# A graph-network kernel: nodes without edges handled by an extra row of counts and operand, own terms on ScalarE, other PSUM banks

## What was changed

- The mask `has_edge` and everything that makes, applies or waits for it is gone. In its place columns 626 and 627 of the one-hot tiles are both 1, so that the last row block of `counts` has the degree in row 126 and in row 127. ScalarE copies that block with a scale and a bias for each row, so that row 126 becomes relu(1 - degree), which is 1 for a node without edges, and the other rows stay what they are. Row 126 of the operand `u_hi` is set to -2^120 once, at the start on VectorE, and that of `u_lo` to 0. The last product of each sum runs over 127 rows, and relu sets such a node to 0.
- The own terms of layers 1 and 2 are read from PSUM by ScalarE, with the bias added, instead of VectorE; `own_ready` now frees their banks.
- Banks: the fifth turned block goes to bank 3, the heads of layer 2 to 4, 5, 6, 7, 0, the groups s to 1-4, agg to 5, 6, 7, 0, y to 1-4.
- In layers 1 and 2 the sums of the first half of the nodes are opened and closed before those of the second half are opened, with one branch for each half instead of one for both.

```diff
@@ -57,7 +57,8 @@
 RING = 36
 PAIRS = (PER + 1) // 2
 OH = (NB - 1) * BLK + P
-IDS, DEGREE = 626, 126
+IDS, EDGELESS, DEGREE = 626, 126, 127
+PENALTY = -2.0 ** 120
 EPS = 1e-5
 
 FULL = 112
...
@@ -224,8 +225,11 @@
         scale = sb("scale", [P, KF], F32)
         shift = sb("shift", [P, NB], F32)
         h0_t = sb("h0_t", [P, KF, NODES_E], F32)
-        u_hi = sb("u_hi", [BLK, NB, D], F32R)
-        u_lo = sb("u_lo", [BLK, NB, D], F32R)
+        u_hi = sb("u_hi", [P, NB, D], F32R)
+        u_lo = sb("u_lo", [P, NB, D], F32R)
+        edgeless_row = sb("edgeless_row", [P, 1], F32)
+        row_sign = sb("row_sign", [P, 1], F32)
+        penalty = sb("penalty", [P, 1], F32)
         own = sb("own", [P, KF, NODES_E], F32)
 
         RAW = 3
...
@@ -331,8 +335,8 @@
         u_hi_ready = sem("u_hi_ready")
         u_lo_ready = sem("u_lo_ready")
         own_ready = sem("own_ready")
-        own_masked = sem("own_masked")
-        has_edge_ready = sem("has_edge_ready")
+        row_signs_ready = sem("row_signs_ready")
+        penalty_ready = sem("penalty_ready")
         counts_bounded = sem("counts_bounded")
         count_rows_ready = sem("count_rows_ready")
         z_read = sem("z_read")
...
@@ -384,24 +388,25 @@
         groups.plan([("u", 0, 4)], u_lo_ready, 5, banks=(7,))
         groups.plan([("own", 0, q) for q in range(4)], own_ready, 1, banks=(5, 6, 7, 5))
         groups.plan(["dev"], flag_ready, 1, banks=(6,))
-        groups.plan([("cnt", 0)], has_edge_ready, 1, banks=(6,))
-        groups.plan([("cnt", 1)], has_edge_ready, 2, banks=(7,))
+        groups.plan([("cnt", 0)], counts_bounded, 2, banks=(6,))
+        groups.plan([("cnt", 1)], counts_bounded, 2, banks=(7,))
         groups.plan([("z", 0, 0), ("z", 0, 1)], z_read, 1, banks=(0, 1))
-        groups.plan([("cnt", 2)], has_edge_ready, 3, banks=(5,))
+        groups.plan([("cnt", 2)], counts_bounded, 3, banks=(5,))
         groups.plan([("z", 0, 2), ("z", 0, 3)], z_read, 3, banks=(2, 3))
         groups.plan([("head", 0, b) for b in range(NB)], x1_added, 1, banks=(4, 6, 7, 0, 1))
         wt_reads = 1
         for l in range(1, LAYERS):
             groups.plan([("u", l, b) for b in range(NB)], u_lo_ready, NB * l + 1,
                         banks=(5, 2, 3, 4, 6) if l == 1 else (5, 6, 7, 4, 0))
-            groups.plan([("own", l, q) for q in range(4)], own_masked, 4 * l + 1, banks=(7, 5, 4, 6))
-            groups.plan([("wt", i) for i in WT_TURNS[l]], weights_t_lo, wt_reads, banks=(7, 5, 4, 6, 7))
+            groups.plan([("own", l, q) for q in range(4)], own_ready, 4 * l + 1, banks=(7, 5, 4, 6))
+            groups.plan([("wt", i) for i in WT_TURNS[l]], weights_t_lo, wt_reads, banks=(7, 5, 4, 6, 3))
             wt_reads += len(WT_TURNS[l])
             groups.plan([("z", l, q) for q in range(4)], z_read, 4 * l + 1, banks=range(4))
-            groups.plan([("head", l, b) for b in range(NB)], x1_added, NB * l + 1, banks=(0, 1, 4, 2, 3))
-        groups.plan([("s", q) for q in range(4)], s_lo_ready, 1, banks=range(4))
-        groups.plan([("agg", q) for q in range(4)], y_ready, 1, banks=range(4, 8))
-        groups.plan([("y", i) for i in range(len(Y_GROUPS))], out_ready, 1, banks=range(4))
+            groups.plan([("head", l, b) for b in range(NB)], x1_added, NB * l + 1,
+                        banks=(0, 1, 4, 2, 3) if l == 1 else (4, 5, 6, 7, 0))
+        groups.plan([("s", q) for q in range(4)], s_lo_ready, 1, banks=range(1, 5))
+        groups.plan([("agg", q) for q in range(4)], y_ready, 1, banks=(5, 6, 7, 0))
+        groups.plan([("y", i) for i in range(len(Y_GROUPS))], out_ready, 1, banks=range(1, 5))
 
 
         def last_half(t):
...
@@ -467,6 +472,8 @@
             pool.wait_ge(padding_ready, 1)
             pool.affine_select(out=degree_f[:, :], in_=degree_f[:, :], compare_op=ALU.not_equal, fill=1.0,
                                base=-DEGREE, pattern=[[0, P]], channel_multiplier=1).then_inc(constants_ready, 1)
+            pool.affine_select(out=edgeless_row[:, :], in_=edgeless_row[:, :], compare_op=ALU.not_equal, fill=1.0,
+                               base=-EDGELESS, pattern=[[0, 1]], channel_multiplier=1).then_inc(constants_ready, 1)
 
             def low_part(n_hi, lo, source, hi):
 
...
@@ -480,24 +487,13 @@
                 pool.tensor_tensor(part[:, :, 0, :], part[:, :, 0, :], part[:, :, 1, :],
                                    ALU.add).then_inc(weights_summed, 1)
 
-            def mask_own_0(h):
-
-                a, e = HALVES[h]
-                pool.wait_ge(has_edge_ready, 2 + h)
-                for f in range(KF):
-                    pool.wait_ge(own_ready, KF * h + f + 1)
-                    pool.tensor_tensor(own[:, f, a:e], own[:, f, a:e], has_edge[:, a:e],
-                                       ALU.mult).then_inc(own_masked, 1)
-
             pool.wait_ge(src_hot_vector, TILES - len(SCALAR_TILES))
             for r in EARLY_SUMS:
                 sum_weights(r)
             low_part(HI_WF1, wf1[1][:, :, :], raw[0][:, 0:KF, :], wf1[0][:, :, :])
-            mask_own_0(0)
             pool.wait_ge(block_built, NB * NB)
             pool.memset(weights_hi[:, :, NODES:NODES_E].bitcast(F32), 0.0)
             pool.memset(weights_lo[:, :, NODES:NODES_E].bitcast(F32), 0.0).then_inc(weights_padded, 1)
-            mask_own_0(1)
             pool.wait_ge(u_lo_ready, NB + 1)
             low_part(HI_WB2, wb[2][1][:, :, :], raw[2][:, KF:2 * KF, :], wb[2][0][:, :, :])
             low_part(HI_WD2, wd[2][1][:, :, :], raw[2][:, 0:KF, :], wd[2][0][:, :, :])
...
@@ -514,8 +510,9 @@
 
             dve.memset(zeros_bf[:, :], 0.0)
             dve.memset(degree_f[:, :], 0.0)
-            dve.memset(src_hot[:, :, IDS:IDS + 1], 1.0)
-            dve.memset(src_hot[:, :, IDS + 1:OH], 0.0)
+            dve.memset(edgeless_row[:, :], 0.0)
+            dve.memset(src_hot[:, :, IDS:OH], 1.0)
+            dve.memset(u_lo[:, NB - 1, :].bitcast(F32), 0.0)
             dve.memset(rel[:, :, PER:2 * PAIRS], -2.0 * WINDOW)
             dve.memset(weight_parts[:, :, :, PER:2 * PAIRS], 0.0)
             dve.memset(eps[:, :], EPS)
...
@@ -526,6 +523,11 @@
                 run = list(run)
                 last = dve.memset(scales[:, run[0]:run[-1] + 1], 0.5 / half)
             last.then_inc(padding_ready, 1)
+            dve.wait_ge(constants_ready, 5)
+            dve.tensor_scalar(row_sign[:, :], edgeless_row[:, :], -2.0, 1.0, ALU.mult, ALU.add).then_inc(row_signs_ready, 1)
+            step.add(dve.tensor_scalar(penalty[:, :], edgeless_row[:, :], PENALTY, None, ALU.mult))
+            step.wait()
+            dve.tensor_copy(u_hi[:, NB - 1, :], penalty[:, :].to_broadcast([P, D])).then_inc(penalty_ready, 1)
             dve.wait_ge(edges_loaded, 32)
             dve.tensor_copy(edge_rows[:, 0:2, :], edge_rows_i[:, :, :]).then_inc(edge_rows_ready, 1)
             stds = [0]
...
@@ -650,20 +652,13 @@
                 a, e = COUNT_COLS[i]
                 return groups.bank[("cnt", i)][:, 0:e - a], slice(a, e)
 
-            def inverse_rows(i, mask=True):
+            def inverse_rows(i):
 
                 c, cols = counts_of(i)
                 groups.wait_filled(dve, ("cnt", i))
                 dve.tensor_scalar(inv_count[:, cols], c, 1.0, None, ALU.max).then_inc(counts_bounded, 1)
-                if mask:
-                    edge_rows_of(i)
                 dve.wait_ge(counts_bounded, i + 1)
                 dve.reciprocal(inv_count[:, cols], inv_count[:, cols]).then_inc(count_rows_ready, 1)
-
-            def edge_rows_of(i):
-
-                c, cols = counts_of(i)
-                dve.tensor_scalar(has_edge[:, cols], c, 1.0, None, ALU.min).then_inc(has_edge_ready, 1)
 
             def add_head(l, b):
 
...
@@ -760,22 +761,10 @@
                 p, lo = turned(i, weights_lo)
                 dve.tensor_tensor(lo, p, turned(i, weights_hi)[1].bitcast(F32), ALU.subtract).then_inc(weights_t_lo, 1)
 
-            def own_term(l, q):
-                f, h = QUADS[q]
-                a, e = HALVES[h]
-                groups.wait_filled(dve, ("own", l, q))
-                if l == 1 and q == 0:
-                    dve.wait_ge(has_edge_ready, len(COUNT_COLS))
-                dve.scalar_tensor_tensor(out=own[:, f, a:e], in0=groups.bank[("own", l, q)][:, 0:e - a],
-                                         scalar=vecs[:, KF * l + f:KF * l + f + 1], in1=has_edge[:, a:e],
-                                         op0=ALU.add, op1=ALU.mult).then_inc(own_masked, 1)
-
             for l in range(LAYERS):
                 if l >= 1:
                     for b in range(NB):
                         low_rows(("u", l, b), b, NB * l + b + 1)
-                    for q in range(4):
-                        own_term(l, q)
                     for i in WT_TURNS[l]:
                         turned_low(i)
                 if l == LAYERS - 1:
...
@@ -990,16 +979,23 @@
                 g = NB * r + s
                 act.wait_ge(block_built, g + 1)
```

(51 more changed lines are left out.)

## The computation

```python
h = relu(layernorm(x))
for W, b in ((W0, b0), (W1, b1), (W2, b2)):
    # m = [h[dst], h[src] - h[dst]] @ W + b ; mean over the edges of each dst
    s = segment_sum(m, dst); cnt = segment_sum(1, dst)
    h = relu(s / maximum(cnt, 1)); xs.append(h)
x1 = x + concatenate(xs) @ Wf + bf
h = relu(layernorm(x1)) @ W
agg = segment_sum(edge_weight * h[dst], src) + bias
y = relu(batchnorm(agg) * gamma + beta)
out = x1 + y
```

## Baseline

| | |
|---|---|
| median of 3 runs | 114.09 us (113.9 to 114.38) |
| profiled execution, its own time | 114.17 us |
| span of its profile | 112.4 us |
| busy: PE, DVE, ACT, POOL | 100.6, 92.5, 57.4, 19.8 us |
| PE busy, from 58 to 76 us | 18.00 us of 18.00 |
| PE busy, from 76 to 94 us | 17.14 us of 18.00 |
| PE busy, from 94 us to the end | 13.88 us |
| granted clock up to 94 us, and after | 1.00, 0.95 |

### Its profile

One profiled execution on the slowest core, in us unless ns is written; L12 is line 12 of the kernel. 1 busy time (PEld: TensorE's weight loads), 2 busy tenths in 40 slices (PEclk: granted clock), 3 DMA queues, 4 the chain that ended last, 5 costly groups with the idle time before them and its releaser, 6 DMA issues.

```text
span 112.4 us, 2688 instructions
## 1 busy us (share of the span) xinstructions
PE 100.6 (89%) x1040; PEld 92.4 (82%) x1040; DVE 92.5 (82%) x266; ACT 57.4 (51%) x143; POOL 19.8 (18%) x27
## 2 busy tenths in 40 slices
PE   0398999799999999999899999998999998999930
PEld 0335898687998899989899999997999997999720
DVE  2399999999999999999986699767989989437950
ACT  2497999997897690312807035506233145141630
POOL 7100000000000099410093700660000000000000
PEclk9999999999999999999999999999999999999997
DMA  1867810000200000000153000000000000000044
GB/s 42 239 207 181 281 34 0 0 6 3 92 7 0 6 9 6 0 0 3 14 172 99 0 0 0 0 6 0 0 6 0 0 0 0 0 0 6 0 109 121
DMA packets 5401, 4.63 MB, mean 41 GB/s; under 512 B 555, under 2 KB 5386, under 8 KB 5386
## 3 DMA queue, kind: packets, MB, share of 16 engines
q1 hardware_dynamic: 4460, 3.68, 11.5%
q10 hardware_dynamic: 926, 0.75, 2.4%
HBM read 3.79 MB, written 0.64 MB: 39 GB/s over the span
## 4 chain that ended last, share of the span: by engine, by line
PE 36%; issue 24%; DVE 21%; ACT 7%; POOL 5%; DMA 3%; DVEq 0%; SPq 0%; POOLq 0%; ACTq 0%
PE bank L1125 8%; PE bank L1127 7%; PE bank L1126 7%; PE bank L1375 7%; DMA edge_rows_i<-in_dst_dram 3%; DVE stats L534 3%; DVE pre L741 3%; DVE x_in L674 2%; POOL parts L480 2%; POOL own L489 2%; PE bank L1415 2%; PE bank L1188 2%; DVE h_lo L751 2%; DVE pre L745 1%; PE bank L1275 1%
## 5 line engine op out<-in xcount | busy, mean ns | idle before, releaser
L581 DVE TENSOR_SCALAR src_hot<-node_id,edge_cols 125x626 f16<-125x626 f16 x77 | 23.5, 380 | 0.0
L1275 PEld LDWEIGHTS bank<-dst_hot,src_hot 125*128 125x128 f16 x505 | 19.0, 98 | 3.3 <-DVE src_hot L581 1.7
L1275 PE MATMUL bank<-dst_hot,src_hot 125*128 125x84 f16 (+6 forms) x505 | 20.4, 195 | 1.4 <-DVE src_hot L581 0.9
L1375 PE MATMUL bank<-counts,u_lo 125*128 125x312 f32 (+1 forms) x60 | 16.3, 308 | 0.0
L1051 ACT ACTIVATE h_hi<-pre 128x312 fp32r<-128x312 f32 (+1 forms) x12 | 5.6, 466 | 18.1 <-DVE pre L745 18.1
L480 POOL TENSOR_TENSOR parts<-parts 125x625 f32<-125x625 f32 x5 | 6.4, 1297 | 43.1 <-DVE src_hot L581 35.9
L1375 PE MATMUL bank<-counts,u_hi 125*128 125x312 f32 (+1 forms) x48 | 14.0, 307 | 0.0
L1375 PEld LDWEIGHTS bank<-counts,u_lo 125*128 125x128 f32 x60 | 10.9, 189 | 0.0
L994 ACT ACTIVATE parts<-bank 125x250 f32<-125x250 f32 x25 | 10.2, 411 | 0.0
L1375 PEld LDWEIGHTS bank<-counts,u_hi 125*128 125x128 f32 x48 | 9.1, 189 | 0.0
L918 ACT ACTIVATE counts<-bank 125x125 fp32r<-125x125 f32 (+1 forms) x25 | 7.4, 297 | 2.0 <-PE bank L1275 2.0
(11 more groups left out here) (143 smaller groups left out, 252.8 us busy)
## 6 DMA issues: line engine op xcount, KB each, us to landing
raw<-in_L_gnn_W_dram SPq DMA_DIRECT2D x3, 512.0 KB, 6.5
x_in<-in_x_dram ACTq DMA_DIRECT2D x1, 560.0 KB
raw<-in_L_gnn_Wf_dram SPq DMA_DIRECT2D x1, 512.0 KB, 3.8
out_dram<-x_in SPq DMA_DIRECT2D x2, 168.0 KB
wf<-in_L_gnn_Wf_dram SPq DMA_DIRECT2D x1, 256.0 KB, 7.8
raw<-in_L_gnn_Wf_dram SPq DMA_DIRECT2D x1, 256.0 KB, 2.8
raw<-in_L_gnn_W_dram SPq DMA_DIRECT2D x1, 256.0 KB, 3.5
out_dram<-x_in SPq DMA_DIRECT2D x2, 112.0 KB
```

The lines of the kernel that those rows point to most:

```text
L581: dve.tensor_scalar(src_hot[:, t % RING, 0:IDS], node_id[:, 0:IDS], edge_cols[:, 0, t:t + 1], None, ALU.is_equal).then_inc(src_hot_vector, 1)
L1275: return pe.matmul(built[s][:, :, n0:n0 + n], src_hot[:, t % RING, BLK * s:BLK * s + P], dst_hot[:, c, :, j // 2, c0:c0 + n, j % 2], start ...
L1375: ins = pe.matmul(bank[KF * h + f][:, 0:e - a], u[:, k, P * f:P * (f + 1)], counts[0:BLK, k, a:e], start=False, stop=(k == NB - 1 and u is ...
```

## A guess before measuring

TensorE works almost without pause from 58 to 94 us, so only its stops, or the vector chain behind it being late, offer savings. 0.4 + 0.5 + 0.4 - 0.1 - 0.1 = 1.1 us less: 113.0 us, range 112.3 to 113.7.

## On the chip

The kernel now needs 1.6% less time.

The changed kernel takes 112.32 us (112.04 to 112.59, 4 runs) against 114.18 us beside it: a ratio of 0.9835, 95% interval 0.9817 to 0.9853, that is 1.9 us less (0.0165 x 114.18). The sign was right; the size was forecast at 1.1 us.

What follows compares the result with a forecast made beforehand.

Steps and rivals of the forecast that it cites:

- the prices of the three stops: TensorE's waits at layer 1's own terms, the fifth turned block and the last head sum: 0.4, 0.5 and 0.4 us saved.
- VectorE gets ahead at the end of layer 0: End of layer 0: without masking, VectorE reaches the layer-1 weight differences and head sums about 0.9 us sooner.
- What that is worth to TensorE: Start of layer 1: TensorE's own terms no longer wait for a head sum; 0.4 us saved with small lags.
- The fifth turned block: Turned blocks: with the fifth now in bank 3, 0.5 us of TensorE's waiting goes.
- The last sums: Wait at the last head sum: new banks remove 0.3 to 0.4 us; late low parts may take back 0.1.
- The low parts of the feature rows: VectorE's chain feeding the last sums' second block: moved some 0.65 us, just enough; if it lags, TensorE waits 0.1 us.
- The own terms on ScalarE give nothing: Later layers: own terms leave VectorE, but TensorE doesn't stop there, so that by itself gives nothing.
- New constants at the start: VectorE ahead of the edge copy: constants nearly fill 2.67 us of idle time; 0.1 us lost with two added branches.
- the forecast's way to a slower kernel: Edge copy 0.3 us or more late, two branches stopping TensorE 0.5 us each, bank gains hidden: 114.8 us; slower 0.06.
- the 0.4 us of layer 0: Saving from the end of layer 0: TensorE starts layer 1's own terms without waiting for a head sum, 0.4 us.

## Looking back

### Why the direction was right and the size wrong

The prediction said 113.0 us, 1.1 us less; measured are 112.32 us, 1.9 us less (ratio 0.9835, 0.9817 to 0.9853). The main cause: three times TensorE no longer waits for a PSUM bank that VectorE has yet to read. From the start of the sums of layer 0 the profile of the changed kernel gains 0.65 us where VectorE is earlier because the masks are gone, 0.71 us where the fifth turned block has a bank of its own, 0.37 us where the last sums don't wait for the last head sum, and 0.32 us by a pause of VectorE that vanished. The steps of the prediction that failed are the prices of the three stops, each read too small from the idle time in the rows (1.3 us in all, measured 1.99), and the pause, which it didn't have. With the masks gone alone the kernel took 1.0 us less, with the banks and the order alone 1.0 us less. TensorE's work didn't change (100.6 and 100.4 us busy).

- **VectorE gets ahead at the end of layer 0, by 0.9 us: right in kind, and enough.** Counted from the first product over `counts`, its last low part of layer 0 begins 1.1 us sooner. The slow pair of low parts beside GpSimd's masking is shown: they took 1.46 us together before and 0.81 us after. With the masks gone alone the pair also took 0.81 us, with the banks and the order alone 1.45 us. It didn't wait for ScalarE's high parts, which were done by 46.4 us before, ahead of its start at 47.05 us. After:

```profile
46.64 0.81 DVE L752 SCALAR_TENSOR_TENSOR h_lo<-pre,h_hi 128x312 fp32r<-128x312 f32 x2
```

  The Trainium skill says that VectorE's second SBUF port is shared with GpSimd, and that GpSimd's instructions and VectorE's two-port ones block each other ("Advanced Engine Details and Errata", VectorE Performance Modes, Mode Summary). The pair of 1.46 us beside GpSimd's 1.80 us would fit that, but no run shows that these low parts use both ports, and none tried the two engines by themselves.

- **What that is worth to TensorE, 0.4 us: this step failed in size; it was 0.65 us.** The forecast took the idle time of the row (0.31, at most 0.4 us). Between starts the stop cost 0.47 us (0.59 instead of 0.12), and the own terms behind it ran in 3.49 us instead of 3.74, as the next two groups no longer stopped for their banks either.

- **The fifth turned block, 0.5 us: this step failed in size too; it was 0.71 us.** Again the row's idle time was taken for the cost; first turned piece to first sum went from 2.51 to 1.78 us. And one mechanism was left out: the gain needs the new order of the sums. With both halves opened first TensorE waits 1.5 us for bank 3, and the kernel took 113.91 us, so that nearly all is lost. The order had been counted as two branches.

- **The last sums, 0.4 us less 0.1: right in the net, by two errors that offset each other.** 0.37 us came. The stop at the last head sum was worth 0.63 us and not 0.4 (1.06 us over three products, 0.43 after; the row's idle time was 0.35). The low parts of the feature rows took back 0.26 us and not 0.1: 0.1 us at the second block, as the prediction had it, and 0.15 us at the third, which it had not. VectorE's low parts of these two blocks and TensorE's first two products of each, after:

```profile
91.53 0.43 DVE L804 SCALAR_TENSOR_TENSOR u_lo<-pre,u_hi 125x256 fp32r<-125x256 f32 x1
93.44 0.43 DVE L804 SCALAR_TENSOR_TENSOR u_lo<-pre,u_hi 125x256 fp32r<-125x256 f32 x1
```

```profile
92.01 0.42 PE L1122 MATMUL bank<-weights_hi,u_hi 125*128 125x312 f32 x1
92.26 0.31 PE L1123 MATMUL bank<-weights_hi,u_lo 125*128 125x312 f32 x1
...
93.92 0.41 PE L1122 MATMUL bank<-weights_hi,u_hi 125*128 125x312 f32 x1
94.17 0.31 PE L1123 MATMUL bank<-weights_hi,u_lo 125*128 125x312 f32 x1
```

  Both blocks start 0.05 us after their low part ends, and the second product follows by 0.25 us instead of 0.15.

- **The own terms on ScalarE give nothing: right.** With them back on VectorE the kernel took 112.1 us (ratio 0.9821, 0.9793 to 0.985), as fast as with them on ScalarE.

- **New constants at the start, at most 0.1 us: right.** VectorE fills the row of the operand and goes straight on to the edge copy:

```profile
3.82 0.29 DVE L530 CAST u_hi<-penalty 128x256 fp32r<-128x256 f32 x1
4.10 0.29 DVE L532 CAST edge_rows<-edge_rows_i 85x250 f16<-85x250 int32 x1
```

  In kernels without these constants the copy starts at 4.05 to 4.24 us, when the edges have landed. The product behind each added branch follows by 0.15 us, as any other. So the forecast's way to a slower kernel, an edge copy 0.3 us late and a stop of 0.5 us at each of the two branches with the bank gains hidden, didn't come about. Its 114.8 us was also mis-added: these terms against the 0.4 us of layer 0 give 115.0 us.

- **Not foreseen: 0.32 us near the end.** VectorE stood for 0.34 us ahead of its affine step, with nothing to wait for but its own shift, which had ended, and for 0.03 us after. The kernel before with four small fills more, or sixteen, has no such pause either (0.04 us), though its masks are in place. What these kernels and the changed one have in common is that the step has another place in VectorE's program. What at that place costs the time no run shows. The Trainium skill names a small store of instructions for each engine, held in lines of 256 instructions ("Advanced Engine Details and Errata", ISA Cache), which would make place count; that the pause was such a reload is not shown.

The sum by the sizes that the runs gave is 0.65 + 0.71 + 0.37 + 0.32 = 2.05 us (2.03 us between the starts of the affine step), less 0.07 us for a later start of the sums, so some 1.96 us. The two profiled executions differ by 1.93 us (114.17 and 112.24). Against the forecast of 1.1 us, the three stops gave 0.69 us more, the pause 0.32 us more, and the low parts of the last sums took 0.16 us more.

### What to carry to other kernels

The idle time that the profile put before a product on TensorE was less than the stop cost at each of the three stops here: take the step between starts, less the undisturbed step, and look at the groups behind it, which may stop for the same reason. Before a group gets another bank, follow the next user of that bank as well: bank 3 paid 0.7 us only with the sums opened later, and cost 1.5 us of waiting in the old order. A change that frees an engine with slack gains nothing where none of its results is being waited for: 4.3 us of VectorE's work gave nothing here.

### What was not expected of the hardware

- A pause of 0.34 us of VectorE went with the place of an instruction in its program: it came in both kernels with the original program of VectorE there, and in none of the six whose program was longer or shorter, in two of them by one busy instruction alone (267 against 266). Each kernel has one profile. A change of some tenths of a microsecond can be such an accident.
- Two low parts of 128x312 on VectorE took 1.46 us beside GpSimd's elementwise product and 0.81 us without it.
- A stop of TensorE with 0.31 us of idle time cost 0.47 us between starts, one with 0.50 us cost 0.73 us, and one with 0.35 us cost 0.63 us with the product behind it.
- The first product over `counts` started between 40.54 and 41.08 us in the eight kernels profiled. TensorE waited 0 to 0.9 us for the first weighted window in these traces, which VectorE makes after its statistics of x: single profiles can't settle a difference of some 0.2 us at the start.
